# Ternary quantization of the w3 strips: from two ScalarE signs and an add to two VectorE compares and a subtraction

### Which function is being tuned?

```python
def _quantize(w):
    gamma = jnp.mean(jnp.abs(w))
    return jnp.clip(jnp.round(w / (gamma + EPS)), -1.0, 1.0)   # EPS = 1e-8

def _bitlinear(x, w):
    return jnp.matmul(x, _quantize(w).T)

# per batch element: x [2048, 2048], w1 and w2 [5632, 2048], w3 [2048, 5632]
x = x + _layernorm(linear_attention(_layernorm(x)))      # q, k, v, rope, elu, causal scan, Wo
h = _layernorm(x)
hidden = _sigmoid(_bitlinear(h, w1)) * _bitlinear(h, w2)
x = x + _layernorm(_bitlinear(hidden, w3))
```

### What was edited?

The w3 strips of both halves are quantized on VectorE alone: (w > t) - (w < -t), which is -1, 0 or 1, in place of -2, 0 or 2. In the first stage the hidden tile's multiplier goes from 0.25 to 0.5 accordingly. The loads of w3 strips wait for the subtraction instead of the second sign. The strips of w1 and w2 stay as they are. The diff, cut to the first stage; the second stage's w3 strips (L1330 to L1353) are changed in the same way.

```diff
-                            i0 = vector.tensor_scalar(r_sig.f32, r_sig.f32, 0.25, 0.25,
+                            i0 = vector.tensor_scalar(r_sig.f32, r_sig.f32, 0.5, 0.5,
                                                       OP.mult, OP.add)
...
                         else:
-                            sync.wait_ge(s3w3s.h, hc - 1)
+                            sync.wait_ge(s3w3v.h, hc - 1)
                         s3w3d[hc % 2].inc(sync.dma_start(out=r_w3s[hc % 2].f32,
                                                          in_=w3b[0, hc]), 16)
 
-                    @block.scalar
-                    def _(scalar, hc=hc):
-                        scalar.wait_ge(s3w3d[hc % 2].h, 16 * (hc // 2 + 1))
-                        if hc >= 1:
-                            scalar.wait_ge(s3w3v.h, hc)
-                        scalar.activation(r_w3q[hc].b16, r_w3s[hc % 2].f32, AF.Sign,
-                                          bias=r_tq.f32[:, 5:6])
-                        s3w3s.inc(scalar.activation(r_w3bb.b16, r_w3s[hc % 2].f32,
-                                                    AF.Sign, bias=r_tq.f32[:, 4:5]))
-
                     @block.vector
                     def _(vector, hc=hc):
-                        vector.wait_ge(s3w3s.h, hc + 1)
+                        vector.wait_ge(s3w3d[hc % 2].h, 16 * (hc // 2 + 1))
+                        if hc == 0:
+                            vector.wait_ge(s_gf.h, gamma_ready)
+                        if hc >= 1:
+                            vector.wait_ge(s3w3v.h, hc)
+                        ia = vector.tensor_scalar(r_w3q[hc].b16, r_w3s[hc % 2].f32,
+                                                  r_tq.f32[:, 4:5], None, OP.is_gt)
+                        ib = vector.tensor_scalar(r_w3bb.b16, r_w3s[hc % 2].f32,
+                                                  r_tq.f32[:, 5:6], None, OP.is_lt)
+                        vbar(vector, ib)
                         s3w3v.inc(vector.tensor_tensor(r_w3q[hc].b16, r_w3q[hc].b16,
-                                                       r_w3bb.b16, OP.add))
+                                                       r_w3bb.b16, OP.subtract))
```

More of the change, by code:

```diff
@@ L1326, in _ @@
                                 if hc3 <= 1:
-                                    sync.wait_ge(s3w3s.h, NHC)
+                                    sync.wait_ge(s3w3v.h, NHC)
                                 else:
-                                    sync.wait_ge(s4w3s.h, hc3 - 1)
+                                    sync.wait_ge(s4w3v.h, hc3 - 1)
                                 s4w3d[hc3 % 2].inc(sync.dma_start(
                                     out=r_w3s[hc3 % 2].f32, in_=w3b[1, hc3]), 16)
-                            @block.scalar
@@ L1334, in _ @@
[L1334 to L1346, removed]
@@ L1348, in _ @@
                             @block.vector
                             def _(vector, hc3=hc3):
-                                vector.wait_ge(s4w3s.h, hc3 + 1)
+                                vector.wait_ge(s4w3d[hc3 % 2].h, 16 * (hc3 // 2 + 1))
+                                if hc3 == 0:
+                                    vector.wait_ge(s3w3v.h, NHC)
+                                    vector.wait_ge(s3t.h, p3_t_final)
+                                else:
+                                    vector.wait_ge(s4w3v.h, hc3)
@@ new lines, in _ @@
+                                ia = vector.tensor_scalar(r_w3q2[hc3].b16,
+                                                          r_w3s[hc3 % 2].f32,
+                                                          r_tq.f32[:, 4:5], None,
+                                                          OP.is_gt)
+                                ib = vector.tensor_scalar(r_w3bb.b16,
+                                                          r_w3s[hc3 % 2].f32,
+                                                          r_tq.f32[:, 5:6], None,
+                                                          OP.is_lt)
@@ L1351, in _ @@
+                                vbar(vector, ib)
                                 s4w3v.inc(vector.tensor_tensor(r_w3q2[hc3].b16,
                                                                r_w3q2[hc3].b16,
-                                                               r_w3bb.b16, OP.add))
+                                                               r_w3bb.b16,
+                                                               OP.subtract))
                     if rnd == 1:
```

### What does the profiler show before the change?

The page is one execution under the profiler, slowest core; times in us unless marked ns, Lnnn a source line. Parts: engine busy times, 40 slices in busy tenths (PEclk is TensorE's granted clock), DMA queues, the critical chain, the costliest instruction groups (busy, mean ns, idle before and its releaser), DMA issues.

```text
span 5952.5 us, 39301 instructions; the slowest of 8 cores (5927.2 to 5952.5 us)
## 1 busy us (share of the span) xinstructions
PE 2839.6 (48%) x12718; PEld 1260.1 (21%) x12718; DVE 1840.2 (31%) x3459; ACT 1569.0 (26%) x1272; POOL 0.2 (0%) x4
## 2 busy tenths in 40 slices
PE   0122232233421212323232576767676767689988
PEld 0011111111211110111111232323232323334433
DVE  5532222222455550444444311111111111112233
ACT  2211111111100003111111244343434444446311
POOL 0000000000000000000000000000000000000000
PEclk9986666666655555666666688888888888899999
DMA  2222222223322233211212222222222222246665
GB/s 99 96 74 74 62 65 71 64 64 92 88 68 75 62 88 107 73 67 57 73 51 65 59 67 79 66 74 74 73 76 68 81 67 82 67 112 175 174 183 168
DMA packets 360171, 502.92 MB, mean 84 GB/s; under 512 B 198809, under 2 KB 198946, under 8 KB 347682
## 3 DMA queue, kind: packets, MB, share of 16 engines
q1 hardware_dynamic: 342208, 424.90, 25.0%
q10 hardware_dynamic: 17762, 75.52, 3.3%
HBM read 424.84 MB, written 65.02 MB: 82 GB/s over the span
## 4 chain that ended last, share of the span: by engine, by line
PE 39%; DMA 18%; DVE 18%; ACT 14%; issue 8%; DVEq 1%; ACTq 1%; SPq 0%
PE psa L1058 12%; PE psb L1058 10%; PE psa L1252 5%; DMA arena<-w3b 4%; PE psa L763 4%; DMA arena<-w1b 4%; DVE arena L216 3%; PE psa L411 3%; PE psb L411 3%; DMA arena<-wqkv 3%; DMA arena<-w2b 3%; DMA arena<-hids 2%; ACT arena L1030 1%; ACT arena L1032 1%; DMA arena<-wo 1%
## 5 line engine op out<-in xcount | busy, mean ns | idle before, releaser
L1058 PE MATMUL psa<-arena 128*128 128x512 bf16 x2816 | 714.9, 418 | 577.4 <-DVE arena L1039 577.4
L1252 PE MATMUL psa<-arena 128*128 128x512 bf16 x2816 | 631.7, 388 | 57.9 <-DMA arena<-hids 57.9
L1058 PE MATMUL psb<-arena 128*128 128x512 bf16 x2816 | 622.1, 379 | 0.0
L216 DVE TENSOR_REDUCE arena<-arena 128x1 f32<-128x512 f32 x528 | 361.8, 685 | 495.7 <-DMA arena<-w1b 169.3
L1058 PEld LDWEIGHTS psa<-arena 128*128 128x128 bf16 x2816 | 294.2, 106 | 990.6 <-issue 722.5
L411 PE MATMUL psa<-arena 128*128 128x512 bf16 x768 | 191.9, 417 | 413.3 <-ACT arena L399 413.3
L411 PE MATMUL psb<-arena 128*128 128x512 bf16 x768 | 190.0, 414 | 402.4 <-ACT arena L399 402.4
L1252 PEld LDWEIGHTS psa<-arena 128*128 128x128 bf16 x2816 | 278.7, 100 | 410.9 <-issue 96.1
L1087 DVE TENSOR_SCALAR arena<-arena 128x1024 f32<-128x1024 f32 x88 | 61.1, 694 | 959.0 <-PE psa L1058 744.1
L1058 PEld LDWEIGHTS psb<-arena 128*128 128x128 bf16 x2816 | 275.5, 98 | 332.2
L763 PE MATMUL psa<-arena 128*128 128x512 bf16 x1024 | 274.4, 435 | 120.5 <-ACT arena L714 102.8
(11 more groups left out here) (120 smaller groups left out, 2907.6 us busy)
## 6 DMA issues: line engine op xcount, KB each, us to landing
arena<-w1b SPq DMA_DIRECT2D x176, 256.0 KB, 3.1
arena<-w2b SPq DMA_DIRECT2D x176, 256.0 KB, 2.7
arena<-w3b SPq DMA_DIRECT2D x176, 256.0 KB, 2.7
arena<-w3b SPq DMA_DIRECT2D x88, 512.0 KB, 6.8
arena<-hids SPq DMA_DIRECT2D x128, 352.0 KB, 5.1
arena<-x SPq DMA_DIRECT2D x32, 1024.0 KB, 6.7
hids<-arena ACTq DMA_DIRECT2D x44, 512.0 KB, 2.6
arena<-wo SPq DMA_DIRECT2D x16, 1024.0 KB, 5.0
```

The source lines that it names most:

```text
L216: i1 = vector.reduce_sum(r_gsum.f32[:, 4 + pp:5 + pp], r_gs[pp].f32, axis=AXL.X, apply_absolute_value=True)
L1058: mm = tensor.matmul(bank(pb + b2), r_q[s % 2].b16[:, 128 * d:128 * (d + 1)], r_xn2t.b16[:, 2048 * d + 1024 * th + 512 * b2: 2048 * d + 10 ...
L1252: mm = tensor.matmul(bank(pb + b), buf.b16[:, 128 * hh:128 * (hh + 1)], w3q_cur[hc].b16[:, 512 * b:512 * (b + 1)], start=(hc == 0), stop=( ...
```

### What were the times without the change?

| | |
|---|---|
| time, median of 3 runs | 5990.65 us (5954.06 to 6073.34) |
| the profiled execution: its time, and its span on the slowest core | 5954.06 us, 5952.5 us |
| span of the 8 cores | 5927.2 to 5952.5 us |
| busy: TensorE, VectorE, ScalarE | 2839.6, 1840.2, 1569.0 us |
| 3300 to 5200 us (first feed-forward stage): TensorE busy, ScalarE busy, VectorE busy, mean granted clock | 1320.0, 789.2, 339.6 us of 1900, 0.83 |
| 5250 to 5600 us (second stage, mostly round 0): TensorE busy, granted clock | 330.2 us of 350, 0.98 |
| TensorE idle before the matmuls of L1058, ended by VectorE's L1039 | 577.4 us |
| TensorE idle before the matmuls of L1252, ended by the hids loads | 57.9 us |

### Faster or slower?

Run time went down by 2.7%.

| | before | after |
|---|---|---|
| median of 12 runs each | 6028.78 us (5941.76 to 6134.91) | 5822.33 us (5783.4 to 5956.84) |
| ratio after / before, 95% interval | | 0.9733 [0.9694, 0.9773] |
| profiled execution: time, span of the slowest core | 5954.06, 5952.5 us | 5819.24, 5817.7 us |
| first matmul of L1058 to first of the second stage, mean of 8 cores | 1887.9 us | 1737.5 us |
| first to last matmul start of the second stage, mean and median of 8 cores | 672.1, 671.5 us | 669.9, 664.2 us |

The change made the kernel 2.7% faster. The ratio leaves out executions in which the cores of one die ran at a lower granted clock; both medians contain them, which is why they differ by more than the ratio says.

A forecast was written before the change was run, and what follows sets the result against it. It took the first stage to be bound by a serial loop, TensorE waiting 13.1 us per chunk on ScalarE's order and VectorE's add. 5954 - 154 - 5 = 5795 us, stated as 5800 us for the median, range 5720 to 5860 us.

The forecast's parts named there:

- the main term: First stage, TensorE's gap before each chunk: falls from 13.1 to about 9.6 us, 44 x 3.50 = 154 us less.
- VectorE's share: First stage: compares about 0.67 us each, 2.1 us with combination and wait, hidden behind ScalarE's w1 work, costing nothing.
- The way named to no gain: First stage: compares over 3 us each delay the w1 add; gap stays 13 us, time about 5950 us.
- The clock: TensorE in the first-stage gap: 9.6 us still exceeds 5.4, slow start stays, nothing added; if it vanished, 90 us more.
- The second stage: Last stage: w3 strips ready about 2 us sooner, hids loads earlier; 5 us taken out of 57.9 us of waits.
- The total: Whole kernel: 5954 us less 154 and 5 gives 5795 us.
- The step that failed: Whole kernel: from 5795 to 5800 us, because the median of before lies above its profiled run.

### Why the prediction held in its mechanism, and which of its terms were off

**The main cause.** The gain is some 3.45 us in each chunk of the first feed-forward stage. ScalarE works in program order, and in it a table load and the two signs of the w3 strip stood between VectorE's product that forms the hidden tile and ScalarE's signs of the next w1 strip, for which TensorE waits. Without them TensorE's wait falls from 13.11 to 9.64 us in the chunks shown; summed over the stage from 577.5 to 429.6 us (mean of the cores), and the stage from 1887.9 to 1737.5 us. With every instruction left on its engine and only ScalarE's w3 signs and VectorE's add moved ahead of the tanh, where ScalarE is idle, the stage took 1739.2 us, although ScalarE was as busy as before (1569.1 us). So which engine quantizes w3 made 2 us of difference there, and its place in the order about 149.

**The size of the main term.** The prediction took 44 x 3.50 = 154 us off the gaps; 147.9 us came off. It counted one gap too many: the one before the first chunk has no w3 work ahead of it. Each of the 43 between two chunks shrank by 3.45 us (on core 7 from 563.1 to 414.9 us in all). The first stage as a whole became 150.4 us shorter.

**VectorE's share.** The prediction put the compares at 0.67 us each, half of the 1346 ns of a tensor_scalar twice as wide, and said that they cost nothing on the path, because VectorE waits for ScalarE's w1 signs anyway. They took 0.743 and 0.747 us, 11% more. A tensor_scalar of the same width with two constants and f32 output took 694 ns in the same trace; what the rest of the difference comes from was not tested. This cost nothing, since VectorE still waits 3.77 us afterwards. Written five times over, the compares lengthened each gap by only about 2.2 us of the 6.04 us added, which shows the slack to be real and its size right. The way named to no gain was compares of over 3 us each. By the slack measured it would have needed more, an estimated 0.745 + (3.47 + 3.77) / 2 = 4.4 us each, before the gap was back at 13.1 us.

**The clock.** The prediction held that a gap of 9.6 us is still long enough for TensorE's clock to fall to half, because it had fallen some 5.4 us after the last matmul, and added nothing. So it did: the granted clock fell in each of the 43 gaps, and the 2816 matmuls into psa (the half of the first stage's matmuls that the gaps stand before) took 713.1 us against 714.9. The 5.4 us that it read off one chunk are the longest of a spread: over the chunks of the kernel before the clock fell 2.0 to 5.4 us after the last matmul, and in the changed kernel likewise. The Trainium skill, "TensorE: Matmul & The Clock Gate", Part 1, gives the two levels 1.2 and 2.4 GHz and one measured return to the lower level 5.2 us after the last matmul; the traces here agree with the levels (a granted clock of 0.5 and 1.0), and their falls lie at 2.0 to 5.4 us.

**The second stage.** The prediction put it at 5 us, out of TensorE's waits for the loads of hids (the hidden tiles in DRAM). With the change in the second stage alone, that stage went from 672.1 to 663.7 us, 8 us less, and TensorE's waits for these loads, which are issued behind the w3 loads in SyncE's order, from 54.0 to 47.4 us. In the changed kernel cores 0 to 5 gained about the same in the mean (671.4 to 662.5 us), though core 3 did not (666.0 to 670.5 us). Cores 6 and 7 lost over 17 us each: their second stages took 689.8 and 694.3 us, after 672.3 and 676.6, at a lower granted clock. The windows of that stage on core 7, of the kernel before and of the changed one (window, its us, busy by engine, granted clock, DMA share, GB/s):

```profile
5239.00:5915.00 676.00, 626.48 (x2813) 277.41 (x2813) 206.03 (x287) 249.52 (x239) 0.00 (x0) 0.98 0.62 174
5105.00:5800.00 695.00, 675.68 (x2816) 289.55 (x2816) 268.66 (x375) 96.83 (x107) 0.00 (x0) 0.90 0.62 170
```

Core 7 set the time of that execution, so for the profiled time the term had the wrong sign. What lowered the clock was not tested; with the change in the second stage alone one core's second stage grew, core 6's, by 4.3 us, and the other seven shrank by 6.5 to 20.0 us.

**The total.** 5954 - 154 - 5 = 5795 us is a ratio of 0.9733; measured was 0.9733 [0.9694, 0.9773]. Part of this exactness is luck: the main term was 4 us too high against the stage's 150.4 us, and the second stage 3 us too low against its 8.4.

**The step that failed.** As a time of the slowest core the sum did not come out. The profiled execution took 5819.24 us, 24 us more than 5795: from 5952.5 to 5817.7 us the span of the slowest core fell by only 134.8 us and not by 159, mostly because of core 7's second stage. Then the prediction put 5 us on top, because the median of the kernel before lies above its profiled execution, and said 5800 us. This step was sized by nothing: that median lay 36.6 us above the profiled execution in 3 runs (5990.65 us) and 74.7 us above it in 12 (6028.78 us), and the changed kernel's, 5822.33 us, lies 27 us above the sum. The medians of before in its 3 and its 12 runs differ by 38 us, so a forecast of a median carries that much uncertainty beside the mechanism. What failed is thus the size of terms, not the chain from ScalarE's order to TensorE's gap.

### What carries over to other kernels?

Where an engine works in program order, look at what stands between the event that starts a serial stretch and the instruction that ends it, and move everything the next consumer does not need to where that engine is idle. Here this alone, with no instruction changed and no engine relieved, gave 148.7 us in its stage, against 150.4 us for moving the work to another engine. Busy shares don't show it: ScalarE was busy for 26% of the span. Before work is put on a second engine, read its slack in the same stretch (3.77 us here), since what goes beyond it comes through: of 6.04 us more work 2.27 us lay beyond the slack, and the gap grew by 2.2 us.

### What did the runs show of the hardware?

- The slow start after a gap depends on more than the gap. With the compares of each w3 strip written five times over, the gaps were longer (11.9 against 9.6 us), and yet TensorE's first 32 matmuls took mostly 8.4 us (mean 8.6 over 41 chunks of core 1), while in the changed kernel and in the one before they wandered between 8.3 and 10.0 us from chunk to chunk (means 9.1 and 9.2, core 7). A chunk lasts some 41.2 us there (1813.7 / 44), 39.5 us in the changed kernel, 42.9 before. The granted clock came back 3.1 us after the first matmul in the mean (core 1), against 4.2 and 4.4 us in the other two (core 7). It looks as if the moment at which the clock comes back were tied to something other than the first matmul, and the rhythm of the chunks happened to suit it; this is an inference, and what fixes that moment was not tested. The Trainium skill, "TensorE: Matmul & The Clock Gate", Part 1, says that the slow stretch differs with the phase at which matmuls begin, which agrees with the spread of 8.3 to 10.0 us.
- A table load stands before the signs of each strip, also where the function before was already Sign: 88 loads at L1030 for 88 strips, 1283 ns each. The second strip's load is not on TensorE's path, the first one's is, in each of the 9.64 us gaps. The Trainium skill, "ScalarE activation tables: per-element evaluation and per-set limits", section "Table sets in the compiler and the runtime", says that loads are placed per block, which agrees with these counts. The Trainium skill, "ScalarE: Activation LUTs", "What ACT_TABLE_LOAD costs", gives 1283 ns, as here, and some 1380 ns more for a drain at a switch; here the Sign starts 1.29 us after the load's start (3598.85 to 3600.14), so nothing of the latter is seen between them, and no run shows whether it lies ahead of a load.
- A tensor_scalar of 128x1024 with a per-partition threshold takes 743 to 747 ns, the one with two constants and f32 output 694 ns (L1087).
